# A vision tower's first attention: maxima of two heads in the halves of TensorE's array, key and query stacks kept whole in DRAM

## The chip, the core and the metric

One Trainium2 chip, one of its cores, one launch. The metric is device microseconds of one execution; three runs of the kernel before were timed, and one more was profiled.

## What is computed

The kernel is a tower of two layers on x of 4 batches with 512 tokens of 256 features each: a token mix, softmax attention, a feed-forward block with binarised weights, then gated delta-rule attention and a mixture of eight experts. The change lies in the first attention and in what stands ahead of it:

```
h = einsum('bhid,oi,od->bho', x, weighted_sum, weight)
q = relu(layernorm(h) @ Wq.T + bq);  k = relu(keys @ Wk.T + bk);  v = relu(values @ Wv.T + bv)
score = einsum('bhsd,bhtd->bhst', q, k) / sqrt(16)        # 16 heads of 16 features, 1024 keys
a = softmax(score) @ v                                      # 4 batches of 512 queries
h = h + transpose(a) reshaped + layernorm(h)
```

## The kernel before, in words

Every engine has its program written out by hand, and semaphores order them. There is no planner: the order of the work on an engine is the order of the lines, and a waiting instruction holds up all that stands behind it on that engine or queue.

**Split into three parts.** Keys and queries are float32 after their projection (`project_out`, L790, on ACT) and are cut into three bfloat16 parts: the first by ACT, the rest on POOL (`take_first`, L622), the second by ACT (`middle_out`, L802), the third on POOL (`take_second`, L628). POOL's queue stores the three parts in `qk_parts` in DRAM (L635), one transfer for each of 12 units (4 of keys, 8 of queries). SP's queue then loads them into two stacks, `kstk` (L482) and `qstk` (`load_queries`, L486): six row blocks of 16 rows per head, in six transfers, so that one matmul over 96 rows sums six of the nine products of parts. Rows 96 and 97 of the stacks hold -1 and the row maxima, so that a matmul over 98 rows gives the score less its maximum.

**Maxima.** For every head, tile of 128 queries and half of the 1024 keys, `maximum` (L1062) does one matmul over 96 rows into a PSUM bank, and DVE takes the maximum of each row (`reduce_max`, L1524). There are 512 of these, numbered k. The first 48 are done among the token mixes (`mix`, L1079) in banks 6 and 7; the others in a ring of three banks (4, 5, 7; `ring_free`, L434).

**The attention loop** has 128 units n (L1167): 16 quads of four heads, each with 8 blocks of 128 keys. In a unit PE does four maxima of the next quads, four score matmuls (L1135) and, for the unit before, four matmuls of probabilities with values in the four column strips of the array (`attend`, L1148), while ACT takes the exponentials (L864). Before, PE's order in a unit is maximum, two scores, maximum, two scores, maximum, attend, maximum.

**A quad's results.** When a quad is done, ACT copies its output (`av_out`), and SP's queue does `move_quad` (L515): it stores the output in DRAM (L519), loads the row sums (L522) and the outputs (L526), waits until DVE has inverted the sums (`invert_sums`, L1531, called in the fourth unit of the next quad, n % 8 == 3), stores them (L529) and loads them spread over rows (`rden`, L531). POOL multiplies and adds, two heads' rows at a time over two quads (`add_pair`, L653), and normalises tiles for the next block (`normal_tile`, L613).

**A quad's maxima.** In the fifth unit of a quad (n % 8 == 4) PE turns the next quad's maxima into rows, ACT copies them (`maxima_row`), and SP's queue does `store_maxima` (L498): a store to DRAM (L502), and after that has landed a load into the stack (L504). `scores` (L1123) waits for that load in the first unit of the quad (L1132). On SP's queue `store_maxima(j + 1)` stands behind `move_quad(j - 1)` (L533 to L543); the queries of batches 2 and 3 are loaded ahead of `move_quad(3)` and `move_quad(7)`.

## Time and profile before

| what | value |
|---|---|
| three runs | 1515.07 us median, 1514.73 to 1520.56 |
| the profiled execution | 1520.0 us, its span 1518.2 us |
| busy in the span | PE 1190.1, DVE 789.8, ACT 502.1, POOL 316.2 us |
| mean granted clock of PE | 0.818 of full |

Times are microseconds from the span's start. The attention loop runs from 141 to 530. In a timeline row "x4" after the shapes says how many instructions one row joins, and the bracket gives the idle time of the engine before it and what ended it. A busy PE is not PE at its peak: its ends are modelled, so starts are what to compare. The clock column is the granted clock as a share of full speed: 1.00 is 2.4 GHz, 0.50 is 1.2 GHz.

### The profile page before, as it was taken

The page shows a single profiled execution, that of the slowest core. Times are in us where ns is not written, and L with a number is a line of the kernel's source. Part 1 is how long each engine was busy: PE and PEld are TensorE (multiplying, and loading weights), DVE is VectorE, ACT ScalarE, POOL GpSimd, SP SyncE. Part 2 cuts the span into 40 slices and gives each one's busy share as a digit, 9 for nine tenths or more (in the row PEclk, how much of TensorE's full clock was granted, in tenths as well). Part 3 has the DMA queues.
Part 4 walks back from the last instruction along what each step waited for, and adds up shares of the span by engine and source line. Part 5 has one row for each costly group of instructions (what it writes and reads, how often), then busy time and mean ns, then how long its engine had stood idle before and what let it go on. Part 6 is the DMA issues. An engine that isn't in the chain of part 4 may idle for free.

```text
span 1518.2 us, 33893 instructions
## 1 busy us (share of the span) xinstructions
PE 1190.1 (78%) x14742; PEld 745.9 (49%) x14742; DVE 789.8 (52%) x1653; ACT 502.1 (33%) x829; POOL 316.2 (21%) x403
## 2 busy tenths in 40 slices
PE   7778998999999999979456154755577559999991
PEld 5544322332323246645234143644455449999991
DVE  2155886797999203313887987366545601121212
ACT  2213776676777831123343011211111211111110
POOL 3535110465511121100211002022200220000004
PEclk9888999999999999979755555555556769999996
DMA  9972004004000020010000000000000189888853
GB/s 318 164 92 101 16 26 61 23 23 63 25 26 20 32 92 1 0 45 1 0 2 2 0 2 2 4 5 5 5 5 5 40 298 370 292 316 291 317 200 114
DMA packets 68709, 129.23 MB, mean 85 GB/s; under 512 B 9234, under 2 KB 47698, under 8 KB 62674
## 3 DMA queue, kind: packets, MB, share of 16 engines
q1 hardware_dynamic: 64930, 115.14, 26.0%
q0 software_dynamic: 3632, 11.93, 2.3%
q8 instruction: 116, 1.90, 0.5%
q14 instruction: 31, 0.25, 0.1%
HBM read 107.60 MB, written 19.40 MB: 84 GB/s over the span
## 4 chain that ended last, share of the span: by engine, by line
PE 64%; DVE 16%; issue 7%; DMA 5%; ACT 4%; POOL 3%; SPq 0%; POOLq 0%; DVEq 0%; ACTq 0%
PE ps L1463 11%; PE ps L1076 7%; PE ps L1148 7%; PE ps L1135 6%; PE ps L1474 5%; PE ps L1239 4%; PE ps L1202 4%; PE ps L1213 4%; DVE arena L1684 3%; PE ps L1088 2%; PE ps L1362 2%; PE ps L1394 2%; DVE arena L1686 2%; DMA av_dram<-arena 2%; DVE arena L1524 1%
## 5 line engine op out<-in xcount | busy, mean ns | idle before, releaser
L1524 DVE TENSOR_REDUCE arena<-ps 128x1 f32<-128x512 f32 x512 | 322.8, 683 | 81.1 <-PE ps L1076 79.8
L864 ACT ACTIVATE arena<-ps 128x1024 f32<-128x1024 f32 x256 | 248.1, 1021 | 89.8 <-PE ps L1135 89.6
L1076 PE MATMUL ps<-arena 96*128 96x512 bf16 x512 | 184.3, 390 | 19.8 <-DMA arena<-qk_parts 10.0
L1463 PE MATMUL ps<-arena 128*128 128x128 f32 x1472 | 170.7, 277 | 1.9 <-issue 1.4
L1463 PEld LDWEIGHTS ps<-arena 128*128 128x128 f32 x1472 | 170.2, 194 | 3.8 <-issue 1.8
L1135 PE MATMUL ps<-arena 98*128 98x512 bf16 x512 | 153.8, 384 | 1.8 <-ACT arena L864 1.4
L1148 PE MATMUL ps<-arena 128*32 128x512 f32 x1024 | 139.0, 615 | 0.6 <-ACT arena L864 0.6
L1855 DVE TENSOR_TENSOR arena<-ps,arena 128x256 f32<-128x256 f32 x92 | 39.1, 425 | 165.4 <-ACT arena L1006 165.4
L1076 PEld LDWEIGHTS ps<-arena 96*128 96x128 bf16 x512 | 42.8, 97 | 162.6 <-DVE arena L1524 116.7
L1006 ACT ACTIVATE arena<-ps 128x256 f32<-128x256 f32 x92 | 35.3, 384 | 207.9 <-PE ps L1463 207.9
L611 POOL TENSOR_TENSOR rstd<-var_eps,minus_half 128x1 f32<-128x1 f32 x64 | 38.6, 604 | 269.4 <-DVE var_eps L1509 269.1
L1474 PE MATMUL ps<-arena 128*128 128x256 f32 x368 | 83.6, 379 | 0.0
L1135 PEld LDWEIGHTS ps<-arena 98*128 98x128 bf16 x512 | 49.0, 99 | 67.6 <-ACT arena L864 15.2
L1362 PE MATMUL ps<-arena 32*32 32x32 f32 x2048 | 40.0, 241 | 41.8 <-issue 24.9
L1474 PEld LDWEIGHTS ps<-arena 128*128 128x128 f32 x368 | 67.9, 189 | 8.9
L782 POOL DMA_INDIRECT arena<-ys_dram,arena x16 | 15.7, 984 | 265.7 <-DMA ys_dram<-arena 261.1
L1290 PE MATMUL ps<-ident,arena 128*128 128x128 f32 x96 | 21.3, 383 | 61.5 <-DVE arena L1691 56.7
L1088 PE MATMUL ps<-arena 128*128 128x256 f32 x256 | 65.7, 387 | 0.2 <-ACT h_res L810 0.2
L1239 PE MATMUL ps<-arena 128*128 128x512 f32 (+1 forms) x192 | 64.5, 500 | 0.5 <-ACT arena L909 0.5
L1202 PE MATMUL ps<-arena 128*128 128x512 f32 x128 | 57.7, 610 | 1.9 <-ACT arena L816 1.9
L769 POOL TENSOR_TENSOR arena<-arena 128x64 f32<-128x64 f32 x124 | 34.5, 300 | 110.5 <-DVE arena L1762 106.2
L1213 PE MATMUL ps<-arena 128*128 128x256 f32 x256 | 55.7, 379 | 0.0
(230 smaller groups left out, 1649.2 us busy)
## 6 DMA issues: line engine op xcount, KB each, us to landing
arena<-in_ew SPq DMA_DIRECT2D x23, 2048.0 KB, 8.2
arena<-in_ew SPq DMA_DIRECT2D x23, 1024.0 KB, 10.7
arena<-in_x_t SPq DMA_DIRECT2D x4, 2048.0 KB, 21.8
arena<-qk_parts SPq DMA_DIRECT2D x24, 256.0 KB, 10.0
qk_parts<-arena POOLq DMA_DIRECT2D x12, 384.0 KB, 6.6
av_dram<-arena SPq DMA_DIRECT2D x16, 256.0 KB, 2.0
arena<-qk_parts SPq DMA_DIRECT2D x6, 512.0 KB, 18.1
xs_dram<-arena POOLq DMA_DIRECT2D x1, 2944.0 KB, 11.8
```

What stands on the lines that cost most here:

```text
L864: act.activation(prob[:, n % 2, 2 * g:2 * g + 2, :], ps[:, 2 * g:2 * g + 2, :], ACT.Exp, scale=DH ** -0.5).then_inc(exp_out, 1)
L1076: pe.matmul(ps[:, bank, :], qstk[0:NPART, b % 2, h, qt * P:(qt + 1) * P], kstk[0:NPART, h, half * S:(half + 1) * S], start=True, stop=True ...
L1088: mm = pe.matmul(ps[:, j % 2, 0:D], x_t[j // 4 % X_SLOTS][:, c, (j % 4) * P:(j % 4 + 1) * P], w_tok[:, c, :], start=(c == 0), stop=(c == 7))
L1135: mm = pe.matmul(ps[:, 2 * g + i, :], kstk[0:NROW, h, kc * P:(kc + 1) * P], qstk[0:NROW, m // 4 % 2, h, :], start=True, stop=True)
L1148: mm = pe.matmul(ps[32 * c:32 * c + 32, 6, :], vaug[:, kc, 4 * (m % 4) + c, :], prob[:, n % 2, c, :], start=(kc == 0), stop=(kc == KC - 1) ...
L1202: mm = pe.matmul(ps[:, 4 + m % 2, :], w1[:, c, m * P:(m + 1) * P], xnt[:, c, b * S:(b + 1) * S], start=(c == 0), stop=(c == FC - 1))
L1213: mm = pe.matmul(ps[:, 6 + j % 2, 0:D], hid[:, b % 2, m, i * P:(i + 1) * P], w2[:, m, :], start=(m == 0), stop=(m == HC - 1))
L1239: mm = pe.matmul(ps[:, s0 + i, 0:n], xnt4[:, c, t * P:(t + 1) * P], w_cat[:, c, lo:lo + n], start=(c == 0), stop=(c == FC - 1))
L1362: mm = pe.matmul(ps[32 * b:32 * b + 32, r, 32 * hh:32 * hh + 32], wq_t5[32 * r:32 * r + 32, t, hh, par, b, :], state[32 * r:32 * r + 32, b ...
L1463: mm = pe.matmul(ps[:, m, (2 * half + i) * ET:(2 * half + i + 1) * ET], ew1[:, slot, c, col:col + P], xst[:, t % 2, c, :], start=(c == 0), ...
L1474: mm = pe.matmul(ps[:, 4 + t % 2, 0:D], eu[:, t % 2, m, :], ew2[:, slot, m, :], start=(m == 0), stop=(m == HC - 1))
L1524: dve.tensor_reduce(mxq[:, m % 2, half, qt, h % 4:h % 4 + 1], ps[:, bank, :], AX.X, ALU.max).then_inc(max_out, 1)
```

## The change

- **Pairs.** `max_of` numbers the maxima anew: a quad m now has heads 2q, 2q + 1, 8 + 2q and 9 + 2q (q = m % 4), and k and k + 1 are of two heads that lie in the two halves of the array's rows. Heads 0 to 7 have their six blocks in rows 0 to 95 as before; heads 8 to 15 have the first four blocks in rows 64 to 127 and the last two in rows 0 to 31, their maxima in rows 32 and 33, and rows 34 to 63 zero. A maximum takes 64 rows, four of the six products. The scores of heads 8 to 15 take 128 rows. PE's order in a unit is two maxima, four scores, two maxima, attend.
- **Stacks.** Each row block is stored in DRAM as often as it stands in a stack: 6 stores of 128 KB for each unit, three issued by ACT (`split_pair`) and three by SP (`store_parts`), none by POOL. A stack is then loaded in three transfers of 96, 64 and 32 rows.
- **Quads.** Outputs and inverted sums are loaded in two transfers each; POOL adds after four quads (`add_batch`). DVE inverts the sums at n % 8 == 5. The queries of batches 2 and 3 are loaded behind `move_quad`. Tile normalisation of the first layer norm goes from POOL to DVE; the counts that semaphores are waited for follow.

```diff
-        qk_parts = nc.dram_tensor("qk_parts", [3, D, NK + B * S], BF16, kind="Internal").ap()
+        k_rows = nc.dram_tensor("k_rows", [2, 6, DH, 8, NK], BF16, kind="Internal").ap()
+        q_rows = nc.dram_tensor("q_rows", [B, 2, 6, DH, 8, S], BF16, kind="Internal").ap()
...
         def max_of(k):
 
-            head, qt, half = k // 8, k % 8 // 2, k % 2
-            return head // NH, head % NH, qt, half
+            m, c, qt, half = k // 32, 2 * (k % 2) + k % 32 // 16, k % 16 // 4, k % 4 // 2
+            return m, c, qt, half
+
+        def head_of(m, c):
+            return 2 * (m % 4) + c % 2 + 8 * (c // 2)
+
+        K_BLOCKS = ((0, 2, 5), (1, 3), (4,))
+        Q_BLOCKS = ((0, 1, 4), (2, 3), (5,))
+
+        def part_rows(u, t, n):
+
+            i, m = divmod(u, 2)
+            if u < 4:
+                rows = k_rows[m, K_BLOCKS[t][n], :, :, S * i:S * i + S]
+            else:
+                rows = q_rows[i - 2, m, Q_BLOCKS[t][n]]
+            return rows.rearrange("d h n -> h d n")
...
+
+            def store_parts(u):
+
+                part = part_k[:, u] if u < 4 else part_q[:, u % 2]
+                sp.wait_ge(pj_split, u + 1)
+                for t, n in ((0, 2), (1, 1), (2, 0)):
+                    sp.dma_start(part_rows(u, t, n), part[:, t]).then_inc(d_kpart if u < 4 else d_qpart[u % 2], 16)
+
+            for u in range(4):
+                store_parts(u)
+            def load_stack(dst, src, done):
+                rows = src.rearrange("p t d h n -> p (t d) (h n)")
+                for par, r, n, at_row in ((0, 0, 96, 0), (1, 0, 64, 64), (1, 64, 32, 0)):
+                    sp.dma_start(dst[at_row:at_row + n, 8 * par:8 * par + 8].rearrange("p h n -> p (h n)"), rows[par, r:r + n]).then_inc(done, 16)
+
+            sp.wait_ge(d_kpart, 384)
+            load_stack(kstk, k_rows, d_kstk)
             load_x(2)
...
             def load_queries(b):
-                for r, t in enumerate(order_q):
-                    sp.dma_start(qstk[r * DH:(r + 1) * DH, b % 2],
-                                 qk_parts[t, :, NK + b * S:NK + (b + 1) * S].rearrange("(h d) n -> d h n", d=DH)
-                                 ).then_inc(d_qstk[b], 16)
+                for m in range(2):
+                    sp.wait_ge(d_qpart[m], 96 * (b + 1))
+                load_stack(qstk[:, b % 2], q_rows[b], d_qstk[b])
 
             sp.wait_ge(v_mm, KC)
             for b in range(2):
-                for m in range(2):
-                    sp.wait_ge(d_qpart[m], 16 * (b + 1))
+                store_parts(4 + 2 * b)
+                store_parts(5 + 2 * b)
                 load_queries(b)
+                if b == 0:
+                    sp.wait_ge(mm_tok, 4)
+                    load_x(3)
+            store_parts(8)
+            store_parts(9)
...
             def store_maxima(m):
 
                 b, q = divmod(m, 4)
                 sp.wait_ge(mx_row, m + 1)
                 sp.dma_start(mx_dram[m % 2], mrow[0:8, m % 2]).then_inc(d_mrow[m % 2], 16)
-                sp.wait_ge(d_mrow[m % 2], 32 * (m // 2) + 16)
-                sp.dma_start(qstk[NPART:NROW, b % 2, 4 * q:4 * q + 4],
-                             mx_dram[m % 2].rearrange("(i h) n -> i h n", i=2)).then_inc(d_mrow[m % 2], 16)
+                sp.wait_ge(d_mrow[m % 2], 48 * (m // 2) + 16)
+                rows = mx_dram[m % 2].rearrange("(i c) n -> i c n", i=2)
+                for r, h in ((NPART, 0), (32, 2)):
+                    sp.dma_start(qstk[r:r + 2, b % 2, 4 * h + 2 * q:4 * h + 2 * q + 2], rows[:, h:h + 2]).then_inc(d_mrow[m % 2], 16)
...
+            store_parts(10)
+            store_parts(11)
...
                 heads = av_dram[m % 2].rearrange("(c r) n -> c r n", c=4)
                 sp.dma_start(rs[:, m % 2], heads[:, DH].rearrange("c (j k) -> c j k", k=16)).then_inc(d_rs, 16)
-                i, half = divmod(m, 2)
-                if i >= 2:
-                    sp.wait_ge(at_add, i - 1)
-                sp.dma_start(attc[64 * half:64 * half + 64, i % 2], heads[:, 0:DH].rearrange("c r n -> c r n")).then_inc(d_attc, 16)
+                b, q = divmod(m, 4)
+                rows = slice(32 * q, 32 * q + 32)
+                sp.wait_ge(at_add, 2 * b)
+                for f in range(2):
+                    sp.dma_start(attc[rows, f], heads[2 * f:2 * f + 2, 0:DH]).then_inc(d_attc, 16)
                 sp.wait_ge(rs_inv, m + 1)
-                sp.wait_ge(d_rden, 16 * m)
+                sp.wait_ge(d_rden, 32 * m)
                 sp.dma_start(rr_dram[m % 2].rearrange("c (j k) -> (c j) k", k=16), rs[:, m % 2]).then_inc(d_av, 16)
                 sp.wait_ge(d_av, 32 * m + 32)
-                sp.dma_start(rden[64 * half:64 * half + 64, i % 2], rr_dram[m % 2].unsqueeze(1).broadcast_to([4, DH, S])).then_inc(d_rden, 16)
+                for f in range(2):
+                    sp.dma_start(rden[rows, f], rr_dram[m % 2, 2 * f:2 * f + 2].unsqueeze(1).broadcast_to([2, DH, S])).then_inc(d_rden, 16)
 
             for j in range(NQ + 1):
-                if j in (4, 8):
-                    b = j // 4 + 1
-                    sp.wait_ge(st_mm, 16 * j)
-                    for m in range(2):
-                        sp.wait_ge(d_qpart[m], 16 * (b + 1))
-                    load_queries(b)
                 if j:
                     move_quad(j - 1)
+                if j in (4, 8):
+                    sp.wait_ge(st_mm, 16 * j)
+                    load_queries(j // 4 + 1)
                 if j + 1 < NQ:
                     store_maxima(j + 1)
...
+
+                pool.wait_ge(d_attc, 128 * (b + 1))
+                pool.wait_ge(d_rden, 128 * (b + 1))
+                for f in range(2):
+                    pstep(pool.tensor_tensor(attc[:, f], attc[:, f], rden[:, f], ALU.mult))
+                    row = h_res[:, 4 * b + 2 * f:4 * b + 2 * f + 2, :].rearrange("p f (s u) -> p f u s", u=2)
+                    pool.tensor_tensor(row, attc[:, f].rearrange("p (f u s) -> p f u s", f=2, u=2), row, ALU.add).then_inc(at_add, 1)
 
             def binarize(c):
 
...
             for q in range(4):
                 rows = slice(4 * q, 4 * q + 4)
@@ -713,14 +739,13 @@
             pool.wait_ge(d_w, 64)
             chunk = 0
             for j in range(1, NQ + 2):
-                if j >= 3 and j % 2:
-                    i = (j - 3) // 2
-                    for t in range(2 * i, 2 * i + 2):
-                        normal_tile(1, t, ln1_out)
                 if j + 1 < NQ:
                     pad_maxima(j + 1)
-                if j >= 2 and j % 2 == 0 and j // 2 <= 2 * B:
-                    add_pair(j // 2 - 1)
+                if j >= 4 and j % 4 == 0:
+                    add_batch(j // 4 - 1)
+                if j >= 5 and j % 4 == 1:
+                    for t in range(j - 5, j - 1):
+                        normal_tile(t)
                 for _ in range(1 + j % 2 if 5 <= j < 10 else 0):
...
+            def split_pair(u):
+
+                project_out(u)
+                project_out(u + 1)
+                for i in (u, u + 1):
+                    act.wait_ge(pj_out, i + 1)
+                    for n in range(2):
+                        act.dma_start(part_rows(i, 0, n), split_of(i)[:, 0]).then_inc(d_kpart if u < 4 else d_qpart[i % 2], 16)
+                middle_out(u)
+                middle_out(u + 1)
+                for i in (u, u + 1):
+                    act.wait_ge(pj_mid, i + 1)
+                    act.dma_start(part_rows(i, 1, 0), split_of(i)[:, 1]).then_inc(d_kpart if u < 4 else d_qpart[i % 2], 16)
...
+                split_pair(4 + 2 * b)
...
             def maximum(k):
 
-                b, h, qt, half = max_of(k)
+                m, c, qt, half = max_of(k)
+                h, b, rows = head_of(m, c), m // 4, slice(64 * (c // 2), 64 * (c // 2) + 64)
                 if k % 128 == 0:
-                    pe.wait_ge(d_qstk[b], 96)
+                    pe.wait_ge(d_qstk[b], 48)
...
-                pe.matmul(ps[:, bank, :], qstk[0:NPART, b % 2, h, qt * P:(qt + 1) * P], kstk[0:NPART, h, half * S:(half + 1) * S],
+                pe.matmul(ps[:, bank, :], qstk[rows, b % 2, h, qt * P:(qt + 1) * P], kstk[rows, h, half * S:(half + 1) * S],
                           start=True, stop=True).then_inc(sm_mm, 1)
...
                     pe.wait_ge(tp_out, NT)
                 if g == 0 and kc == 0:
-                    pe.wait_ge(d_mrow[m % 2], 32 * (m // 2 + 1))
+                    pe.wait_ge(d_mrow[m % 2], 48 * (m // 2 + 1))
                 for i in range(2):
-                    h = 4 * (m % 4) + 2 * g + i
-                    mm = pe.matmul(ps[:, 2 * g + i, :], kstk[0:NROW, h, kc * P:(kc + 1) * P], qstk[0:NROW, m // 4 % 2, h, :],
+                    h, rows = head_of(m, 2 * g + i), slice(0, P if g else NROW)
+                    mm = pe.matmul(ps[:, 2 * g + i, :], kstk[rows, h, kc * P:(kc + 1) * P], qstk[rows, m // 4 % 2, h, :],
...
-                    mm = pe.matmul(ps[32 * c:32 * c + 32, 6, :], vaug[:, kc, 4 * (m % 4) + c, :], prob[:, n % 2, c, :],
+                    mm = pe.matmul(ps[32 * c:32 * c + 32, 6, :], vaug[:, kc, head_of(m, c), :], prob[:, n % 2, c, :],
...
-                for i, k in enumerate(ks[:2]):
+                for k in ks[:2]:
                     maximum(k)
-                    scores(n, i)
-                if not ks:
-                    scores(n, 0)
-                    scores(n, 1)
-                for k in ks[2:3]:
+                scores(n, 0)
+                scores(n, 1)
+                for k in ks[2:]:
                     maximum(k)
                 if n:
                     attend(n - 1)
-                for k in ks[3:]:
-                    maximum(k)
...
+            dve.memset(kstk[32:64, 8:NH], 0.0)
...
+            for j in range(4):
                 dve.wait_ge(tok_out, j + 1)
                 ln_stats(j)
+                if j:
+                    ln_apply(0, j - 1)
+            dve.wait_ge(d_load["v"], 48)
+            for kc in range(KC):
+                value_tile(kc)
+                if kc == 1:
+                    ln_apply(0, 3)
+            dve.wait_ge(d_kpart, 384)
+            dve.memset(qstk[32:64, :, 8:NH], 0.0)
+            for j in range(4, 9):
+                dve.wait_ge(tok_out, j + 1)
+                ln_stats(j)
+                ln_apply(0, j)
+            for j in range(9, NT):
+                for i, k in enumerate(range(7 * (j - 9), min(7 * (j - 8), LEAD))):
+                    reduce_max(k)
+                    if i == 2 and j > 9:
+                        ln_apply(0, j - 1)
+                dve.wait_ge(tok_out, j + 1)
+                ln_stats(j)
+            ln_apply(0, NT - 1)
             for n in range(NU_ATT):
                 for k in range(LEAD + 4 * n, LEAD + 4 * n + 4):
                     if k < NM:
                         reduce_max(k)
-                if n % KC == 3 and n >= KC:
+                if n % KC == 5 and n >= KC:
                     invert_sums(n // KC - 1)
-                if n >= 24 and n % 16 in (8, 9):
-                    i = n // 16 - 1
-                    dve.wait_ge(at_add, i + 1)
-                    ln_stats(2 * i + n % 2)
+                if n >= 43 and 11 <= n % 32 < 15:
+                    b = n // 32 - 1
+                    dve.wait_ge(at_add, 2 * b + 2)
+                    ln_stats(4 * b + n % 32 - 11)
```

## Rows read from the trace of the kernel before

**Rows 1.** Windows of 50 us: engines' busy us (instructions), clock, DMA share, GB/s.

```profile
200.00:250.00 50.00, 49.88 (x284) 14.96 (x281) 44.35 (x79) 38.46 (x42) 7.29 (x12) 1.00 0.35 47
```

**Rows 2.** Timeline of PE and DVE, one unit: start, us, what [idle before].

```profile
207.72 0.60 PE L1076 MATMUL ps<-arena 96*128 96x512 bf16 x2
...
208.15 2.48 DVE L1524 TENSOR_REDUCE arena<-ps 128x1 f32<-128x512 f32 x4 [0.63 <-PE ps L1076]
...
209.25 0.38 PE L1076 MATMUL ps<-arena 96*128 96x512 bf16 x1
...
209.56 1.07 PE L1148 MATMUL ps<-arena 128*32 128x512 f32 x8
...
210.55 0.61 PE L1076 MATMUL ps<-arena 96*128 96x512 bf16 x2
```

**Rows 3.** Timeline of SP's queue, one quad.

```profile
193.86 0.35 SPq L519 DMA_DIRECT2D av_dram<-arena  x1
...
203.15 0.34 SPq L529 DMA_DIRECT2D rr_dram<-arena  x1
204.57 0.53 SPq L531 DMA_DIRECT2D arena<-rr_dram  x1
...
208.70 0.24 SPq L504 DMA_DIRECT2D arena<-mx_dram  x1
216.97 0.35 SPq L519 DMA_DIRECT2D av_dram<-arena  x1
```

**Rows 4.** Timeline of DVE, just before that quad's inverted sums are stored.

```profile
202.88 0.24 DVE L1534 RECIPROCAL arena<-arena 128x16 f32<-128x16 f32 x1
```

**Rows 5.** Timeline: who waited for the two small transfers.

```profile
208.64 1.27 POOL L657 TENSOR_TENSOR arena<-arena 128x512 f32<-128x512 f32 x1 [5.11 <-DMA arena<-rr_dram]
...
516.24 0.54 SPq L522 DMA_DIRECT2D arena<-av_dram  x1
...
518.31 0.25 DVE L1534 RECIPROCAL arena<-arena 128x16 f32<-128x16 f32 x1 [4.99 <-DMA arena<-av_dram]
```

**Rows 6.** SP's queue: store and load of a maxima row, nothing ahead.

```profile
159.57 0.29 SPq L502 DMA_DIRECT2D mx_dram<-arena  x1
160.88 0.25 SPq L504 DMA_DIRECT2D arena<-mx_dram  x1
```

**Rows 7.** An idle stretch of PE, and the granted clock after it.

```profile
362.71 0.61 PE L1076 MATMUL ps<-arena 96*128 96x512 bf16 x1 [3.53 <-DVE arena L1524]
...
363.00:364.00 1.00, 0.99 (x6) 0.41 (x6) 1.00 (x3) 0.07 (x1) 0.00 (x0) 0.50 0.23 71
...
369.00:370.00 1.00, 1.00 (x6) 0.43 (x5) 0.71 (x2) 0.06 (x1) 0.92 (x2) 1.00 0.04 8
```

**Rows 8.** SP's queue: the quads in which queries are loaded.

```profile
240.44 0.34 SPq L519 DMA_DIRECT2D av_dram<-arena  x1
...
271.91 0.35 SPq L519 DMA_DIRECT2D av_dram<-arena  x1
...
348.51 0.34 SPq L519 DMA_DIRECT2D av_dram<-arena  x1
...
378.12 0.34 SPq L519 DMA_DIRECT2D av_dram<-arena  x1
```

**Rows 9.** Timeline of PE, front of the kernel.

```profile
31.29 7.09 PE L1028 MATMUL ps<-arena 128*128 128x256 f32 x32
...
76.54 1.03 PE L1088 MATMUL ps<-arena 128*128 128x256 f32 x4
87.52 0.61 PE L1076 MATMUL ps<-arena 96*128 96x512 bf16 x1 [9.95 <-DMA arena<-qk_parts]
```

**Rows 10.** Windows of 5 us in the front, columns as in rows 1.

```profile
10.00:15.00 5.00, 4.02 (x10) 1.63 (x9) 4.43 (x10) 3.91 (x6) 1.40 (x2) 1.00 1.05 402
45.00:50.00 5.00, 2.65 (x6) 1.34 (x7) 0.00 (x0) 0.74 (x2) 2.42 (x3) 0.50 1.08 111
```

**Rows 11.** Groups by line, DVE's normalisation of a tile.

```profile
L1515 DVE TENSOR_SCALAR xn<-h_res,mv,rstd 128x256 f32<-128x256 f32 x32 | 13.0, 405 | 0.9 <-POOL rstd L611 0.9
```

More of the change, by code:

```diff
@@ L473, in _ @@
             sp.wait_ge(consts, 3)
-            sp.dma_start(kstk[NPART:NROW].rearrange("p h (a n) -> p (h a) n", a=2),
-                         mrow[0:2, 0].unsqueeze(1).broadcast_to([2, 2 * NH, S])).then_inc(d_load["q"], 16)
+            sp.wait_ge(wtok_ok, 1)
+            for r, h in ((NPART, 0), (32, 8)):
+                sp.dma_start(kstk[r:r + 2, h:h + 8].rearrange("p h (a n) -> p (h a) n", a=2),
+                             mrow[0:2, 0].unsqueeze(1).broadcast_to([2, NH, S])).then_inc(d_load["q"], 16)
@@ L684, in binarize @@
                     pstep(ins)
-            take_first(0)
-            take_first(1)
-            for u in range(4):
-                take_second(u)
-                if u < 2:
-                    take_first(u + 2)
+            split_pair(0)
+            split_pair(2)
             for j in range(4):
-                normal_tile(0, j, ln_out)
-            split_queries(0)
+                rstd_of(0, j)
+            split_pair(4)
             for j in range(4, 9):
-                normal_tile(0, j, ln_out)
-            split_queries(1)
+                rstd_of(0, j)
+            split_pair(6)
             for j in range(9, 13):
-                normal_tile(0, j, ln_out)
-            split_queries(2)
-            normal_tile(0, 13, ln_out)
+                rstd_of(0, j)
+            split_pair(8)
+            rstd_of(0, 13)
             pad_maxima(0)
-            for j in range(14, NT):
-                normal_tile(0, j, ln_out)
-            split_queries(3)
+            rstd_of(0, 14)
+            rstd_of(0, 15)
+            split_pair(10)
             pool.wait_ge(ln_out, NT)
@@ L836, in _ @@
             act.wait_ge(d_load["bias"], 16)
-            project_out(0)
-            project_out(1)
-            for u in range(4):
-                middle_out(u)
-                if u < 2:
-                    project_out(u + 2)
+            split_pair(0)
+            split_pair(2)
             for j in range(4):
@@ L853, in _ @@
             tok_copy(14)
-            act.wait_ge(d_load["q"], 32)
+            act.wait_ge(d_load["q"], 48)
             maxima_row(0)
@@ L1112, in _ @@
             queries(1)
-            pe.wait_ge(d_kstk, 96)
+            pe.wait_ge(d_kstk, 48)
             for j in range(9, NT):
@@ L1534, in invert_sums, with value_tile @@
                 dve.reciprocal(rs[:, m % 2], rs[:, m % 2]).then_inc(rs_inv, 1)
-            for j in range(NT):
-                for k in range(7 * (j - 9), min(7 * (j - 8), LEAD)) if j >= 9 else ():
-                    reduce_max(k)
+            def value_tile(kc):
+                dve.wait_ge(v_mm, kc + 1)
+                dve.tensor_tensor(vtmp[:, kc % 2], ps[:, 6 + kc % 2, 0:D], bias_v, ALU.add).then_inc(v_out, 1)
+                dve.wait_ge(v_out, kc + 1)
+                dve.tensor_scalar(vaug[:, kc, :, 0:DH], vtmp[:, kc % 2].rearrange("p (h d) -> p h d", h=NH), 0.0, None,
+                                  ALU.max)
+            for j in range(4):
                 dve.wait_ge(tok_out, j + 1)
                 ln_stats(j)
+                if j:
[19 more added lines that the diff above has]
+            ln_apply(0, NT - 1)
             for n in range(NU_ATT):
```

66 lines of the change are left out of this document (19 added, 47 removed).

## The prediction, made before the changed kernel was run

> **What bounds the kernel now.** I read the slices and windows first, to find the stage that the change touches. In the attention loop PE is busy for 49.88 of 50 us at full clock, DVE for 44.35 [rows 1]: PE is the bound, DVE close behind. The timeline of one unit shows how. A unit lasts 210.55 - 207.72 = 2.83 us; its eight bfloat16 matmuls start 0.217 apart, and the attend takes 0.99 [rows 2]. DVE needs 2.48 for four maxima, 0.60 from one start to the next, and idles 0.63 or less between units [rows 2].
>
> Then I read SP's queue, since quads hand over there. A quad takes 216.97 - 193.86 = 23.11 us, eight units and a turn of maxima (0.43) [rows 3]. In it the inverted sums are stored at 203.15, `rden` is issued 1.42 later, and the load of the next quad's maxima goes out at 208.70 [rows 3]. That is 0.06 after `rden` has landed, at 208.64 [rows 5], though the 8 KB store ahead of that load takes 1.31 where nothing is in front of it [rows 6]: the store lands right behind `rden`. Today none of this stops PE. In the front PE is stopped 9.95 us by the query stack [rows 9], whose loads into 16 partitions run at 111 GB/s, while the loads of the first 20 us run at 402 [rows 10].
>
> **Part 1, pairs.** Two maxima at once save 2 x 0.217 = 0.43 per unit. Against that, PE now changes the form of its array into the pair and out of it twice more per unit. The nearest row is the attend: it starts 0.31 after the maximum ahead of it, which takes 0.217 elsewhere [rows 2], so one change costs about 0.1, two 0.2. PE's unit becomes 2.60. Bounds: DVE's own work, 44.35/50 of 2.89 (an eighth of a quad [rows 1, 3]), is 2.56 per unit; no overlap at all leaves 2.83. I take 2.60, the sum of rows. 116 units have maxima: -0.24 x 116 = **-28**.
>
> The Trainium skill (TensorEngine Tiling (Array Packing), Key Properties) says that different tiles run in parallel and that a change of tiling mode, not of tile, drains the array. By the first alone, without the second, a unit would be DVE's 2.56; the attend's row agrees with the second; no row shows 64-row tiles.
>
> **Part 2, the quad's hand-over.** The inverse moves from the fourth unit of a quad to the sixth, and `store_maxima`, behind `move_quad` on SP's queue, moves with it. Behind SP's wait for the inverse stand the `rden` loads, the maxima's store and load, and then PE's scores. From the start U of the sixth unit: pair and change 0.32, four scores 0.87, change 0.10, so the second pair starts at 1.29. DVE starts 0.43 after a matmul does [rows 2], at 1.72, the last reduce at 2.32, the reciprocal at 2.92; the store goes out 0.27 later [rows 4], at 3.19; `rden` 1.42 later [rows 3], at 4.61. The maxima's load now follows `rden` by 4.13 [rows 3]. `rden` becomes two transfers of 32 rows. A transfer that small rows need lands after 2.07 [rows 5]; `rden` takes 4.07 [rows 3, 5], so its 128 KB take 2.0 us, 64 GB/s: only some of the DMA engines carry it. If each half uses half as many, and the same ones, the load follows after up to 6.1; if they share, after 4.13. I take 5.0: U + 9.6. The second load goes out 0.3 later and lands after 2.07 [rows 5]: U + 12.0. The scores that wait are due at 3 x 2.60 + 0.32 = U + 8.1. PE stops for **3.9**, with ends of 3.0 and 5.0.
>
> The Trainium skill (DMA: Bandwidth & Descriptors, Why a DMA increments its semaphore by 16 and not by 1) says that a transfer issued by SP or ACT is split over as many engines, up to 16, as divide the slowest dimension of both its sides, and over the lowest-numbered ones. By that each half has two engines, the same two, and the stop would be the 5.0; `rden`'s 64 GB/s agrees with four engines today.
>
> Quads 3 to 16 wait so, 14; in the last DVE has no maxima left and inverts early, so 13 count: 13 x 3.9 = **+50**.
>
> **Part 3, the clock.** After 3.53 us without a matmul PE ran at 1.2 GHz from 362.7 until about 369 and did there half the work [rows 7]; about 6 us so cost 3. Idle stretches of 3.9 should do likewise; since the row shows one such stretch alone, I take 2 each (ends 0 and 3): 13 x 2 = **+26**.
>
> **Part 4, the query loads in the loop.** Today they go ahead of `move_quad`, and those two quads take 31.47 and 29.61 [rows 8], 8.4 and 6.5 over 23.11. Moved behind, they stand ahead of `store_maxima` instead: three issues of 0.5 and 1.5 MB, at 402 GB/s [rows 10] 3.9 us, so about 5 more of stop. 2 x 5 - 14.9 = **-5**; ends -15 (hidden) and +5.
>
> **Part 5, the front.** Values end at 38.4 [rows 9]. ACT's six transfer issues for each pair of units, 0.5 each as on SP [rows 3], and DVE's statistics now ahead of the values delay that by 3; then DVE normalises at 0.405 [rows 11] and nothing waits for POOL. Turns (2.6), projection (3.5), five mixes (17.3) and the next queries (5.7), at their full-clock lengths in the timeline of PE, put the mix with the first maxima at 70.5 instead of 76.54. The stop up to 87.52 [rows 9] goes too if the stacks land by then: 6 + 11 = -17. The front's 48 maxima stand alone among float32 matmuls, two changes of 0.1 each: +9 (none: DVE's extra tile still adds 3). Three microseconds of ACT's issues stand ahead of the first exponentials: +3. Less waiting for the last tile: -4. Together **-9**; ends -16, and +2 if 16 of 24 key stores are late and the stop stays in part.
>
> **Edits at nothing.** The zeroed rows are written while DVE waits for weights and for stores; with no such wait they would cost a few us once. `add_batch` and normalisation after the last quad lie beside the feed-forward block of three other batches; without it, some 10. POOL, with four tiles at once ahead of its binarising, may be a unit late twice; that falls into the stops. All after 530 is untouched.
>
> **Sum.** -28 + 50 + 26 - 5 - 9 = +34. The profiled execution took 1520.0, 5 over the median of the runs; on that median, 1515.07 + 34 = **1549**. About 0.5% (7.6 us) is what a measurement of this kernel can tell from no change.
>
> **Rivals.** *The maxima's store overtakes `rden` (not slower).* If the halves lie on engines that the store needn't wait for, it lands after 1.31 [rows 6]: its issue at U + 5.75, load at 7.1, landed 9.4, a stop of 1.3. A stop that short need not drop the clock. Then -28 + 13 x 1.3 - 5 - 9 = -25, **1490**. It decides below a stop of 3.2 with the clock held, or of about 1.2 with it lost. Against it: the 0.06 of [rows 3, 5]. Chance 0.20.
>
> *The stop stands, but the clock holds*, because a pair stands in front and ACT's and DVE's queues are full behind: +8, **1523**. For it, the one stretch in [rows 7]; 0.18.
>
> *The change doesn't do what it says: pairs don't overlap*, or changes of form eat it. Units stay at 2.83, scores fall due at 8.8, stops are 3.2: 13 x 3.2 + 26 - 5 - 9 = +54, **1569**. No row shows 64-row tiles; column strips do overlap [rows 2]. 0.16.
>
> **How the numbers follow.** Forecast 0.46 (its own range 1528 to 1572). Of the first rival 0.17 is faster by over 0.5% and 0.03 within; of the second 0.10 within and 0.08 slower; the rest is slower: faster 0.17, same 0.13, slower 0.70. The range reaches past the middle of the first rival and past that of the third, which leaves out about half of each: 1488 to 1574.
>
> **What would show it.** After: pairs that start within some 10 ns; a unit of 2.6; SP's maxima load some 5 us after `rden`'s issue; a row of PE waiting about 4 us for the maxima's load at the start of most quads, with the clock at 0.50 behind it; quads of 25 to 28 us; no stop at 77 in the front. Quads under 23 would prove part 2 wrong; a unit of 2.83, part 1.

## The result, and the profile after

The changed kernel takes 1577.70 us (median of 4 runs, 1576.32 to 1586.62) against 1516.27 us of the kernel before beside it: a ratio of 1.0414, 95% interval 1.0376 to 1.0452, slower. The forecast was 1549 with a range up to 1574: the sign was right, the size was not (+34 forecast, +61 measured). The profiled execution was the longest of the four, 8.9 over their median. It spans 1584.8 us against 1518.2, 66.6 more, and three stretches divide that. To the first scores it is 161.09 us instead of 141.36, **+19.7** (forecast -9). From there to the end of the last attend it is 440.5 instead of 388.3, **+52.2** (forecast +43). Behind that, where nothing was changed, it is 983.2 instead of 988.5, -5.3.

**The loop.** One unit in the timeline of PE, which answers to [rows 2]:

```profile
188.09 1.07 PE L1181 MATMUL ps<-arena 128*32 128x512 f32 x8
189.09 0.39 PE L1109 MATMUL ps<-arena 64*128 64x512 bf16 x2
189.41 1.04 PE L1168 MATMUL ps<-arena 98*128 98x512 bf16 x4
...
190.70 1.07 PE L1181 MATMUL ps<-arena 128*32 128x512 f32 x8
```

A pair (x2) lasts 0.39, as long as one maximum did, and a unit 190.70 - 188.09 = 2.61 instead of 2.83. SP's queue over one quad, which answers to [rows 3]:

```profile
187.27 0.35 SPq L554 DMA_DIRECT2D av_dram<-arena  x1
200.56 0.35 SPq L565 DMA_DIRECT2D rr_dram<-arena  x1
201.99 1.22 SPq L568 DMA_DIRECT2D arena<-rr_dram  x2
203.26 0.44 SPq L534 DMA_DIRECT2D mx_dram<-arena  x1
207.47 0.54 SPq L538 DMA_DIRECT2D arena<-mx_dram  x2
214.37 0.35 SPq L554 DMA_DIRECT2D av_dram<-arena  x1
```

The inverted sums are stored 13.29 us into the quad (before: 9.29), and the maxima's load goes out 5.48 behind `rden`'s first issue (before: 4.13). What PE does then, in its timeline, and two windows of 1 us behind it (columns as in [rows 1]):

```profile
209.42 1.87 PE L1168 MATMUL ps<-arena 98*128 98x512 bf16 x4 [3.83 <-DMA arena<-mx_dram]
...
214.00:215.00 1.00, 1.00 (x5) 0.29 (x4) 0.73 (x2) 0.34 (x1) 0.00 (x0) 0.50 0.00 0
215.00:216.00 1.00, 1.00 (x9) 0.35 (x11) 0.60 (x2) 0.80 (x1) 0.00 (x0) 1.00 0.70 262
```

PE stands still for 3.83 us and then runs at 1.2 GHz (0.50) until 215: 5 matmuls in a microsecond instead of 9. The waits of PE have this 14 times (us in all, times, longest):

```profile
PE ps L1168 <- DMA arena<-mx_dram: 59.9, 14, 12.1
```

Two of the 14 are the quads that load queries, here SP's queue and PE's timeline in the first of them:

```profile
284.42 1.22 SPq L568 DMA_DIRECT2D arena<-rr_dram  x2
285.75 1.51 SPq L508 DMA_DIRECT2D arena<-q_rows  x3
287.31 0.40 SPq L534 DMA_DIRECT2D mx_dram<-arena  x1
296.57 0.52 SPq L538 DMA_DIRECT2D arena<-mx_dram  x2
...
298.50 1.86 PE L1168 MATMUL ps<-arena 98*128 98x512 bf16 x4 [10.30 <-DMA arena<-mx_dram]
```

**The front.** PE's timeline around the first maxima and two mixes later, the issue of the query stack's loads on SP's queue, and windows of 2 us; they answer to [rows 9]:

```profile
66.12 3.72 PE L1121 MATMUL ps<-arena 128*128 128x256 f32 x16 [2.07 <-DMA arena<-in_x_t]
...
71.57 1.49 SPq L508 DMA_DIRECT2D arena<-q_rows  x3
...
75.35 1.03 PE L1121 MATMUL ps<-arena 128*128 128x256 f32 x4
81.65 0.61 PE L1109 MATMUL ps<-arena 64*128 64x512 bf16 x1 [5.27 <-DMA arena<-q_rows]
...
94.31 0.60 PE L1109 MATMUL ps<-arena 64*128 64x512 bf16 x1
...
132.20 0.39 PE L1109 MATMUL ps<-arena 64*128 64x512 bf16 x1
132.51 0.70 PE L1121 MATMUL ps<-arena 128*128 128x256 f32 x2
133.15 0.39 PE L1109 MATMUL ps<-arena 64*128 64x512 bf16 x1
...
80.00:82.00 2.00, 0.35 (x1) 0.10 (x1) 0.00 (x0) 0.00 (x0) 1.62 (x2) 0.50 1.02 274
116.00:118.00 2.00, 2.00 (x5) 0.91 (x5) 0.96 (x2) 0.37 (x1) 0.00 (x0) 0.50 0.00 0
120.00:122.00 2.00, 2.00 (x7) 0.88 (x8) 1.49 (x3) 0.00 (x0) 0.00 (x0) 1.00 0.00 0
```

The stop is 5.27 us instead of 9.95 and ends 5.9 us earlier, but PE then stays at 1.2 GHz for nearly 40 us. Three mixes with maxima take 12.6 us each in that stretch (the first from 81.65 to 94.31). At full clock one takes 7.06, its maxima 0.95 apart. The kernel before needed 5.12 at full clock, its maxima 0.65 apart:

```profile
123.00 0.38 PE L1076 MATMUL ps<-arena 96*128 96x512 bf16 x1
...
123.66 0.38 PE L1076 MATMUL ps<-arena 96*128 96x512 bf16 x1
```

### The profile page after: what moved, and what is told of

Read it like the earlier page. It is cut to its first block, busy times and chain, and to the rows that moved or that the text cites. A ratio compares the mean times of both kernels' runs of the same rounds, so it can differ in the third digit from the quotient of the medians.

```text
span 1584.8 us, 33986 instructions
## 1 busy us (share of the span) xinstructions
PE 1208.7 (76%) x14742; PEld 726.7 (46%) x14742; DVE 808.5 (51%) x1671; ACT 501.7 (32%) x829; POOL 285.8 (18%) x375
## 4 chain that ended last, share of the span: by engine, by line
PE 57%; DVE 16%; DMA 8%; issue 7%; POOL 4%; ACT 3%; SPq 2%; ACTq 1%; POOLq 0%; DVEq 0%
PE ps L1492 11%; PE ps L1168 5%; PE ps L1503 5%; PE ps L1181 5%; PE ps L1109 4%; PE ps L1268 4%; DMA mx_dram<-arena 4%; PE ps L1231 4%; PE ps L1242 3%; PE ps L1121 3%; DVE arena L1545 2%; DVE arena L1732 2%; PE ps L1391 2%; PE ps L1423 2%; PE ps L1361 2%
## 5 line engine op out<-in xcount | busy, mean ns | idle before, releaser
L1545 DVE TENSOR_REDUCE arena<-ps 128x1 f32<-128x512 f32 x512 | 329.3, 685 | 152.3 <-PE ps L1109 150.4
L1168 PE MATMUL ps<-arena 98*128 98x512 bf16 (+1 forms) x512 | 145.5, 407 | 62.0 <-DMA arena<-mx_dram 59.9
L1492 PEld LDWEIGHTS ps<-arena 128*128 128x128 f32 x1472 | 170.4, 194 | 3.2 <-issue 1.2
L1181 PE MATMUL ps<-arena 128*32 128x512 f32 x1024 | 146.1, 645 | 0.6 <-ACT arena L896 0.6
L1109 PE MATMUL ps<-arena 64*128 64x512 bf16 x512 | 125.1, 412 | 9.0 <-DMA arena<-q_rows 5.3
L1109 PEld LDWEIGHTS ps<-arena 64*128 64x128 bf16 x512 | 29.1, 93 | 185.3 <-DVE arena L1545 138.9
L1168 PEld LDWEIGHTS ps<-arena 98*128 98x128 bf16 (+1 forms) x512 | 40.7, 101 | 137.3 <-issue 80.9
L1121 PE MATMUL ps<-arena 128*128 128x256 f32 x256 | 83.0, 458 | 6.5 <-ACT h_res L849 4.4
L1503 PE MATMUL ps<-arena 128*128 128x256 f32 x368 | 83.6, 379 | 0.0
L1503 PEld LDWEIGHTS ps<-arena 128*128 128x128 f32 x368 | 67.9, 189 | 8.9
L1121 PEld LDWEIGHTS ps<-arena 128*128 128x128 f32 x256 | 50.7, 217 | 29.3 <-issue 15.9
L1242 PE MATMUL ps<-arena 128*128 128x256 f32 x256 | 55.7, 379 | 0.0
```

The source lines that it names most:

```text
L1109: pe.matmul(ps[:, bank, :], qstk[rows, b % 2, h, qt * P:(qt + 1) * P], kstk[rows, h, half * S:(half + 1) * S], start=True, stop=True).then ...
L1121: mm = pe.matmul(ps[:, j % 2, 0:D], x_t[j // 4 % X_SLOTS][:, c, (j % 4) * P:(j % 4 + 1) * P], w_tok[:, c, :], start=(c == 0), stop=(c == 7))
L1168: mm = pe.matmul(ps[:, 2 * g + i, :], kstk[rows, h, kc * P:(kc + 1) * P], qstk[rows, m // 4 % 2, h, :], start=True, stop=True)
L1181: mm = pe.matmul(ps[32 * c:32 * c + 32, 6, :], vaug[:, kc, head_of(m, c), :], prob[:, n % 2, c, :], start=(kc == 0), stop=(kc == KC - 1), ...
L1242: mm = pe.matmul(ps[:, 6 + j % 2, 0:D], hid[:, b % 2, m, i * P:(i + 1) * P], w2[:, m, :], start=(m == 0), stop=(m == HC - 1))
L1492: mm = pe.matmul(ps[:, m, (2 * half + i) * ET:(2 * half + i + 1) * ET], ew1[:, slot, c, col:col + P], xst[:, t % 2, c, :], start=(c == 0), ...
```

## Experiments

Each was timed against the kernel before on its own chip, so ratios are compared. The changed kernel itself, run again beside the last versions:

> The changed kernel as it is, run beside the best one on the same chip: 1570 to 1585, 14 stops at the hand-overs and some 41 us at 0.50 in the front; if the low clock in the front varies from run to run, a spread of over 10 us.

1580.41 us (1570.31 to 1594.17), ratio 1.0469 (1.0404 to 1.0534). The stops are there, 13 of them over 0.8 us; the front is not the same:

```profile
88.00:90.00 2.00, 2.00 (x5) 0.72 (x4) 1.00 (x2) 0.00 (x0) 0.00 (x0) 0.50 0.54 192
96.00:98.00 2.00, 2.00 (x7) 0.88 (x8) 1.72 (x4) 0.00 (x0) 0.00 (x0) 1.00 0.91 250
```

The low clock ended at 95 us, not at 119, and the first scores came at 152.0. So how long it lasts varies from one execution to the next, while the 0.95 from one maximum to the next at full clock does not.

### The front: 64 rows, or the transfers?

The kernel before, front maxima on 64 rows:

```diff
-pe.matmul(ps[:, bank, :], qstk[0:NPART, ...], kstk[0:NPART, ...], ...)
+rows = slice(0, 64 if k < LEAD else NPART)
+pe.matmul(ps[:, bank, :], qstk[rows, ...], kstk[rows, ...], ...)
```

> The kernel before, with one edit: the 48 maxima that stand among the token mixes of the front use the first 64 rows of the stacks instead of 96 (the loop's maxima keep 96). Theory A, the form of the array: each of these maxima now costs two changes of form, 0.95 us from one maximum to the next instead of 0.65, which is 48 x 0.29 = 14 us more, and after the stop at 77 us the clock stays at 0.50 for some 35 us instead of 5, which is some 15 us more; together about 1545. Theory B, the front's loss in the changed kernel comes from its transfers and queues (stores by ACT and SP, later loads) and not from the 64 rows: within 4 us of the kernel before, clock back after 5 us. Between them (A's 14 without the clock): about 1530.

1537.28 us, ratio 1.015 (1.0089 to 1.0211), single runs from 1525.6 to 1554.3. The profiled run, the longest of the four, has its stop of 9.97 us at the same place as the kernel before, and then, in windows of 10 us:

```profile
100.00:110.00 10.00, 10.00 (x19) 3.60 (x18) 4.15 (x6) 0.00 (x0) 1.60 (x2) 0.50 0.34 33
130.00:140.00 10.00, 9.41 (x22) 3.72 (x21) 3.66 (x8) 1.86 (x5) 1.78 (x2) 0.50 0.01 2
```

The kernel before is at full clock again by 94 us; here it is not until 144. No transfer was touched, so theory B falls. The time lies between 1530 and A's 1545; the mean granted clock, 0.805 in the profiled run and 0.816 to 0.823 in the other three, fits a sooner return in those.

The reverse, the changed kernel with its front maxima on all rows (both groups of heads then give the six-block product):

```diff
+if k < LEAD:
+    rows = slice(0, P if c // 2 else NPART)
```

> The changed kernel, with one edit: the 48 maxima of the front use all rows of their head (96, or 128 with the zeroed rows) instead of 64; pairs in the loop stay. Theory A: a mix with seven maxima takes 5.1 us at full clock instead of 7.06, the clock is back some 5 us after the stop at 76 us instead of 38 us, and the time falls by about 14 + 15 to 1548. Theory B: the mixes stay near 7 us or the clock stays low: over 1565.

1561.36 us, ratio 1.0342 (1.0304 to 1.0381). First scores at 135.28, 25.8 earlier than in the profile of the changed kernel, its whole span 26.9 shorter. The medians differ by 16.3; that the front of the changed kernel's other runs was shorter, as in the repeat, would fit, but they were not profiled. The stop is the same, what follows is not:

```profile
82.12 0.61 PE L1111 MATMUL ps<-arena 96*128 96x512 bf16 x1 [5.28 <-DMA arena<-q_rows]
...
88.00:90.00 2.00, 2.00 (x11) 1.50 (x9) 2.00 (x4) 0.37 (x1) 0.00 (x0) 1.00 0.54 192
```

Is the drop made by the alternation, or by the stop? The changed kernel with the stop filled by work that nobody reads:

```diff
+for i in range(28):
+    pe.matmul(ps[:, 6, 0:D], ident[:, :], w_tok[:, i % 8, :], start=True, stop=True)
 for j in range(9, NT):
     mix(j, range(7 * (j - 9), min(7 * (j - 8), LEAD)))
```

> The changed kernel, with one edit: 28 matmuls whose result nobody reads (float32, 0.217 us each, some 6 us in all) stand ahead of the first mix with maxima, where PE otherwise stops 5.3 us for the query stack; the maxima stay on 64 rows. Theory A, the stop drops the clock, and the alternation of 64-row and 128-row matmuls only keeps it down: no drop, the mixes take 7.06 us from the start, the first scores come near 142 us instead of 161, and the time is about 1558. Theory B, the alternation drops the clock by itself: 0.50 from about 82 us on again, first scores at 160 or later, no gain.

1560.05 us, ratio 1.0358 (1.0314 to 1.0402). In PE's timeline and windows:

```profile
75.08 12.25 PE L1149 MATMUL ps<-arena,ident 128*128 128x256 f32 x56
...
80.00:90.00 10.00, 10.00 (x44) 7.64 (x43) 1.20 (x2) 0.00 (x0) 0.79 (x1) 1.00 0.81 286
90.00:100.00 10.00, 10.00 (x34) 4.35 (x33) 7.88 (x15) 0.37 (x1) 0.55 (x1) 1.00 0.70 185
```

The clock holds through the same mixes: the stop drops it. Each filling matmul is two instructions, 0.43 us, so they last 12.25 us and the first maximum comes at 88.1 instead of 82: 6 of the 10 us by which the first scores (152.5) missed 142. That the time is near A's 1558 is luck: the first scores came 8.5 earlier than in the changed kernel, not 19, and the ratios differ by about as much. Most of the rest is the chip, on which the kernel before takes 1508.82 and not 1516.27.

The same filling in the first of these experiments:

```diff
+for i in range(22):
+    pe.matmul(ps[:, 6, 0:D], ident[:, :], w_tok[:, i % 8, :], start=True, stop=True)
```

> The kernel before with its front maxima on 64 rows, as in the first experiment, and one more edit: 22 matmuls that nobody reads (0.43 us each, 9.5 in all) ahead of the first mix with maxima, where PE otherwise stops 10 us. Theory A, the 64-row form costs 48 x 0.29 = 14 us by itself and the rest of the first experiment's loss is the clock that the stop dropped: mixes of 7.06 us at 1.00 throughout, about 1515 + 14 - 3 = 1526, and the runs of one kernel within 8 us of each other instead of 29. Theory B, the loss is not the stop's: over 1535, stretches at 0.50 among the mixes.

1522.31 us (8 runs, 1516.68 to 1532.99), ratio 1.0046 (1.0018 to 1.0074); the clock is 1.00 from 75 to 115 us and first scores come at 149.86, 8.5 later than in the kernel before. So against the kernel before the form costs 7 to 9 us: 48 x 0.29 = 14, less what that kernel itself loses to the low clock behind its own stop and later in the front. The rest of the first experiment's 23 us was the clock. The spread, 16 us, was not as narrow as expected.

### The hand-over of a quad

```diff
-if n % KC == 5 and n >= KC:
+if n % KC == 3 and n >= KC:
     invert_sums(n // KC - 1)
```

> The changed kernel, with one edit: the inverse of a quad's sums at the fourth unit again instead of the sixth. Theory A, the inverse sets when the next quad's maxima are loaded: the load goes out two units (5.2 us) earlier, the 12 ordinary stops of 2.2 to 4.2 us (37.5 in all) go and with them the 12 stretches at half clock behind them (about 2.5 us each, 30); of the two stops of 10.3 and 12.1 where queries are loaded some 5 each stays: about 1500. Theory B, the maxima's own store and load, in two transfers behind rden's two, are late by themselves: stops of over 2 us stay and the time is over 1535. Theory C, the clock falls for another reason than the stops: stops gone, clock dips stay, about 1530.

1532.46 us, ratio 1.0134 (1.0078 to 1.019). The ordinary stops are gone, and so is the half clock behind them; quads take 21.44 us. Of the stops of the query loads 6.1 and 5.6 are left, as expected. What was not expected is a stop of 4.5 us at two turns of maxima, where PE waits for POOL, with half clock behind it again. The loop is 57.9 us shorter than in the changed kernel, where 78 were expected: those two stops cost some 14 of the difference. The time is 32 above A's 1500 and just under B's 1535.

Then the queue itself. The inverse stays late, but SP takes the maxima first and the query loads last:

```diff
 if j:
     move_quad(j - 1)          # up to the heads' loads
-    ...                       # wait for the inverse, rden
-if j in (4, 8): load_queries(j // 4 + 1)
 if j + 1 < NQ:
     store_maxima(j + 1)
+if j:
+    move_inverse(j - 1)       # wait for the inverse, rden
+if j in (4, 8): load_queries(j // 4 + 1)
```

> The changed kernel, with one edit in SP's queue: the next quad's maxima are stored and loaded ahead of the wait for the inverse, and the two query loads of the loop stand behind them; the inverse stays at the sixth unit. Theory A, the maxima were late only for what stood ahead of them: all 14 stops (59.9 us) and the half clock behind them (some 35) go, every quad takes about 21.5 us, and the time is about 1483. Theory B, the inverse itself or its transfers hold something else up (the sums' bank, the accumulation of the heads): quads of over 24 us and over 1520.

1511.90 us (10 runs, 1502.85 to 1525.57), ratio 0.9988 (0.9953 to 1.0023). SP's queue over one quad, and one of the three stops that PE has left, all of one kind:

```profile
210.34 0.34 SPq L554 DMA_DIRECT2D av_dram<-arena  x1
220.89 0.29 SPq L534 DMA_DIRECT2D mx_dram<-arena  x1
222.75 0.54 SPq L538 DMA_DIRECT2D arena<-mx_dram  x2
223.63 0.35 SPq L569 DMA_DIRECT2D rr_dram<-arena  x1
231.68 0.34 SPq L554 DMA_DIRECT2D av_dram<-arena  x1
...
319.57 0.58 PE L1138 MATMUL ps<-ident_b,arena 128*8 128x128 bf16 x4 [4.58 <-POOL arena L686]
```

No wait for the maxima is left and a quad takes 21.34: what stood ahead of the maxima's store on SP made them late, nothing else. The loop fell from 440.5 to 372.1, by 68.4: 59.9 of stops, less 10.4 for POOL (13.3 of stops where there were 2.9), and so some 19 of clock. The time was 29 above the expectation: those 10.4 make up 26 of it together with 16 of the 35 that were put down for the clock. The three quads with POOL's stops take 28.7, 29.5 and 27.9, 22 us too much together, stop and half clock taken as one.

How much of the stop was the inverse's place, and how much the split of `rden`? First the place alone, in the kernel before:

```diff
-if n % KC == 3 and n >= KC:
+if n % KC == 5 and n >= KC:
     invert_sums(n // KC - 1)
```

> The kernel before, with one edit: the inverse of a quad's sums at the sixth unit instead of the fourth. Theory A, the place of the inverse alone makes the stops: the next quad's maxima are loaded 2 x 2.83 = 5.7 us later against a slack of 3.1, a stop of about 2.6 at each ordinary hand-over, and half a clock for some 5 us behind each; 12 x (2.6 + 2.5) is some 60, about 1575. Theory B, the stops need the two halves of rden and of the maxima (5.5 us from rden's issue to the maxima's load instead of 4.13): within 10 us of the kernel before. Between them: stops without the clock, about 1545.

1542.42 us, ratio 1.0215 (1.0171 to 1.026). SP's queue and PE's timeline:

```profile
190.57 0.53 SPq L531 DMA_DIRECT2D arena<-rr_dram  x1
194.55 0.24 SPq L504 DMA_DIRECT2D arena<-mx_dram  x1
...
196.18 0.59 PE L1135 MATMUL ps<-arena 98*128 98x512 bf16 x2 [2.07 <-DMA arena<-mx_dram]
...
196.00:198.00 2.00, 1.82 (x10) 0.67 (x14) 0.97 (x2) 1.19 (x2) 0.00 (x0) 1.00 0.00 0
223.00:225.00 2.00, 2.00 (x9) 0.24 (x10) 0.69 (x1) 0.77 (x2) 0.00 (x0) 0.50 0.00 0
```

Thirteen stops, 28.1 us in all, with the load 3.98 behind `rden`: the place alone makes them. The last two rows are windows of 2 us behind the first and the second of them, the second a stop of 1.66: the clock fell behind ten of the thirteen, not behind all. The loop is 32.1 longer and not 60, also because two stops of PE for DVE, 3.53 in [rows 7] and this one of the kernel before, have gone:

```profile
256.15 0.56 PE L1076 MATMUL ps<-arena 96*128 96x512 bf16 x1 [5.04 <-DVE arena L1524]
```

So 28.1 less 8.6 is stops, and some 13 is left for the clock. Why DVE no longer stops PE there stays open. Then the split alone, taken further in the changed kernel:

```diff
-for f in range(2):
-    sp.dma_start(rden[rows, f], rr_dram[m % 2, 2 * f:2 * f + 2].unsqueeze(1).broadcast_to([2, DH, S]))
+for c in range(4):
+    r = 32 * q + 16 * (c % 2)
+    sp.dma_start(rden[r:r + DH, c // 2], rr_dram[m % 2, c:c + 1].broadcast_to([DH, S]))
```

> The changed kernel, with one edit: rden goes out in four transfers, one head in 16 rows each, instead of two of two heads in 32 rows; the bytes are the same. Theory A, each of the two is carried by few engines and the maxima's store queues behind them on those: four transfers of 16 rows spread wider, and although two more issues of 0.6 us stand ahead of the store, the maxima's load goes out some 4.0 us behind rden's first issue instead of 5.5; the 12 ordinary stops shrink by about 1.5 and the time falls to 1550 to 1560. Theory B, each transfer adds a time of its own (two took 1.5 us longer than one): the load goes out 7 us or more behind the first issue, stops of 4.5 to 5, and about 1600.

1545.92 us, ratio 1.0179 (1.0147 to 1.0212). SP's queue and PE's timeline:

```profile
204.23 1.72 SPq L569 DMA_DIRECT2D arena<-rr_dram  x4
207.59 0.52 SPq L538 DMA_DIRECT2D arena<-mx_dram  x2
...
209.34 1.03 PE L1169 MATMUL ps<-arena 98*128 98x512 bf16 x4 [1.51 <-DMA arena<-mx_dram]
```

Four transfers of the same bytes let the maxima's load go out 3.36 us behind the first issue, two did so after 5.48; the ordinary stops shrink to between 0.85 and 2.6, and quads 1 to 3 take 22.9, with the clock at 1.00 behind their stops. The time is 4 below A's range. So the two halves were slow for how their rows are laid out, not for being two. The Trainium skill (DMA: Bandwidth & Descriptors, Why a DMA increments its semaphore by 16 and not by 1) has a transfer spread over the largest number of engines, up to 16, that divides the slowest dimension of both sides. By that it is 2 for two heads of 16 rows and 16 for one head's 16 rows. Both times agree with it; which engines were used no view here shows.

### The pairs

The mended kernel below, with both maxima of a pair in the same half:

```diff
-m, c, qt, half = k // 32, 2 * (k % 2) + k % 32 // 16, k % 16 // 4, k % 4 // 2
+m, c, qt, half = k // 32, k % 2 + 2 * (k % 32 // 16), k % 16 // 4, k % 4 // 2
```

> The mended kernel, with one edit: the two maxima of a pair lie in the same half of the array (the heads are taken in another order, nothing else differs). Theory A, the gain of a pair is the overlap of the halves: 0.217 us more per pair that now runs one after the other, 2 x 0.217 per unit, but with the second half's pair no other change of form; a unit of about 3.04, quads of 24.8, 116 x 0.43 = 50 us more than the mended kernel. Theory B, the unit is DVE's anyway or the pair gains little: under 15 us more.

1509.06 us (10 runs), ratio 1.0007, 33 above the mended kernel. Its unit in PE's timeline:

```profile
222.60 1.06 PE L1192 MATMUL ps<-arena 128*32 128x512 f32 x8
223.60 0.60 PE L1117 MATMUL ps<-arena 64*128 64x512 bf16 x2
...
225.64 0.64 PE L1192 MATMUL ps<-arena 128*32 128x512 f32 x4
```

A pair in one half takes 0.60 instead of 0.39, a unit 3.04 instead of 2.61: the overlap of the halves is worth 0.43 per unit, and without it a unit is 0.21 slower than with the single maxima before (2.83), about the 0.2 that were put down for the changes of form. That it cost 33 and not 50 is in part that slower quads hide POOL's two stops, which cost the mended kernel 12.5 us in two quads.

### Put together

All edits that helped, and POOL's binarising spread over more quads:

```diff
-for _ in range(1 + j % 2 if 5 <= j < 10 else 0):
+for _ in range(1 if 5 <= j < 13 else 0):
     binarize(chunk)
```

> The changed kernel with all edits that helped together: front maxima on all rows, the 28 filling matmuls, the maxima stored ahead of the inverse, the query loads behind them; and one new edit, one weight chunk binarised by POOL in each of eight quads instead of eight chunks in five quads, against the three stops of 4.1 to 4.6 us that were left. If the parts add up: 1512 less 26 (front) less 3 x 7 (stops and the clock behind them) less some 3, about 1462, with quads of 21.3 us throughout and first scores before 134 us. If a stop comes back in another place (POOL late again, the heads' sums late): over 1475.

1476.44 us, ratio 0.9787 (0.9749 to 0.9826): quads of 21.34, and two of 27.8 and 27.4, where POOL adds a batch of heads and then still binarises a chunk. (The fifth quad, in which PE also takes the means of the weights, is long in every kernel here: 30.75, and 30.01 in the kernel before.)

```profile
362.23 0.58 PE L1140 MATMUL ps<-ident_b,arena 128*8 128x128 bf16 x4 [3.12 <-POOL arena L686]
```

The first scores come at 142.19, behind the 12 us of filling. Both mended:

```diff
-for i in range(28):
+for i in range(13):
...
-for _ in range(1 if 5 <= j < 13 else 0):
+for _ in range(1 if 5 <= j < 15 and j % 4 else 0):
```

> The mended kernel, with two edits: 13 filling matmuls instead of 28, since each turned out to be two passes of 0.217 us and the 28 ran 6 us past the landing of the query stack; and no weight chunk binarised in the two quads in which POOL also adds a batch of heads (the stops of 3.1 and 2.3 us that the mended kernel kept stand there). If both hold: 6.6 for 15 matmuls of 0.43 us, and two quads of 27.6 that become 21.4 to 23.3, some 10: 1476 less 16 is about 1460. If the front was not waiting for the fillers: about 1467; if POOL is late in another quad: about 1470.

1466.33 us (1464.72 to 1469.86), ratio 0.969 (0.9654 to 0.9726): first scores at 132.71, the loop 352.0 us against 388.3 of the kernel before, no stop over 0.6 us in it but the 1.36 at its start. The time is 6 above the expectation, which was reckoned from a chip on which the kernel before takes 1508.82; here it takes 1515.62. By the ratios the two edits gave 14.7 of the 16. It is faster than both kernels.

## Why the prediction was wrong

**Part 1 was right.** 2.60 was forecast, 2.61 is in the trace; 116 units x 0.22 = 26 where 28 stood. The third rival (pairs don't overlap) falls by the unit of 2.61, and pairs in one half show what it would have been.

**Parts 2 and 3 were right.** The load of the maxima was put 5.0 behind `rden`, between 4.13 and 6.1; it was 5.48. The stop was put at 3.9 with 2 of lost clock behind it. That PE does half the work at 0.50 can't be read from [rows 7], which have six matmuls in either window; the windows of the changed kernel show it, 5 against 9. In quads 1 to 3 the stops are 3.83, 3.80 and 3.27, and these quads take 27.1, 27.7 and 27.0 against the 21.34 of a quad without stop: 5.9 more, 3.6 of them stop and 2.3 clock. Over the nine quads with nothing else in them the forecast was +4.0 each (3.9 + 2 - 8 x 0.24); measured +3.8. The stop of eleven ordinary quads is 3.3 on average, nearer to the lower end of 3.0 than to 3.9. The first two rivals fall: the store doesn't overtake `rden`, and the clock doesn't hold.

**Part 4 was too small**, by some 6 us in all: the two quads with queries were to take 1.5 more each than before on average, with the stops in; they take 34.35 and 35.43, 2.9 and 5.8 more. The 5 of the forecast were 3.9 for the transfers and the rest for three issues. The issues take 1.5, but the maxima's load follows their store by 9.3 us instead of 4.2, so the transfers cost 5.1. In the second of these quads it is 9.8, and `rden` itself goes out 1.1 later. The stops are 10.3 and 12.1 where 8.9 stood.

**POOL was costed at nothing**, "may be a unit late twice; that falls into the stops". With the stops there it cost 2.33 at 467 us and 0.53 at 349; with them gone it came up three times, 4.1 to 4.6 each. It is the next bound behind the one that was argued over.

**Part 5 is the step that failed**: -9 forecast, +19.7 measured, 29 of the 33 by which the sum was short of the profile. Three terms in it were wrong. (a) "The stop goes too": mixes with maxima began at 75.35, not at 70.5 (values end at 43.5, not 41.4, and PE waits 2.07 at 66.1 for the third part of the tokens, whose load now stands behind the key stack), and SP issued the query stack's loads only at 71.57, behind stores that it issued from 54.3 to 64.4. They landed at 81.65, so a stop of 5.27 stayed: +10 on the forecast. (b) Two changes of form at 0.1 each were charged per lone maximum; the trace has 0.29: 14 instead of 9, +5. The Trainium skill (TensorEngine Tiling (Array Packing), Key Properties) says that a change of tiling mode drains the array; the 0.29 agrees with that in kind. (c) The clock was not in this part at all. The stop dropped it, as stops did in part 3, but among the 64-row maxima it stayed down for three mixes, 3 x (12.6 - 7.06) = 17. From these 32 some 3 go off: the kernel before loses 2.3 behind its own stop too (its first mix with maxima takes 7.38 instead of 5.12), and the end of the front was a little better than forecast. That the stop drops the clock is shown by the two filled kernels. That the 64 rows keep it down longer is what the kernels with and without them say, one profile each: with 64 rows 0.50 stood for 14, 41, 41, 41, 41 and 61 us in those that have the stop, with all rows for 7, 10 and 14. Why it rises late there, and why not always, stays open. In the repeat, where it rose after 14, the first scores came at 152.0, still 20 behind the forecast: there (a) and (b) are most of the miss. The prediction's end of "+2 if the stop stays in part" was therefore far too low; with (b) and (c) as possible costs the range would have reached past 1590.

The -5.3 behind the loop has no cause that was tested. In the profiles of this study the same stretch, with the same 12238 matmuls, takes between 970.8 and 989.0; its mean granted clock is 0.74 in the kernel before, 0.75 in the changed one and 0.76 in the shortest.

## What to carry to other kernels

A change of the array's form is cheap where several instructions share it and dear where a single one stands among others (here 0.2 us for four maxima in the loop, 0.29 for each one in the front): count the changes wherever the helper is used, not only in the loop that it was meant for. A stop of PE can cost more than its length: in the changed kernel's loop the clock fell to half behind 12 of the 14. So price both, and ask what runs in that time; work that nobody reads, put into a stop that can't be removed, can pay. On an in-order queue the transfer that PE waits for belongs ahead of waits that PE doesn't care for; here that alone was worth some 65 us, and with the front and POOL mended as well the whole came to 3.1% under the kernel before. Of the 54 us between the two profiles 9 lie in the stretch behind the loop, which nothing here explains.

## What the runs showed that was not expected

Two transfers of 32 rows were slower (5.48 us to the next load) than four of 16 rows with the same bytes (3.36). The time at 1.2 GHz behind one and the same stop varied between executions of one kernel: 14 us or 41.
